# Expert stage of a Perceiver block: deeper look-ahead, and gate and up weights loaded per slot tile

**Profiler page.** The page is one execution under the profiler, slowest core; times in us unless marked ns, Lnnn a source line. Parts: engine busy times, 40 slices in busy tenths (PEclk is TensorE's granted clock), DMA queues, the critical chain, the costliest instruction groups (busy, mean ns, idle before and its releaser), DMA issues.

```text
span 251.7 us, 6373 instructions
## 1 busy us (share of the span) xinstructions
PE 216.5 (86%) x2091; PEld 175.7 (70%) x2091; DVE 154.5 (61%) x515; ACT 138.3 (55%) x420; POOL 120.4 (48%) x256
## 2 busy tenths in 40 slices
PE   6889999999999999997769951779998998887970
PEld 6667877777777777775536641379898888787970
DVE  2688778686868777776373878343545555443812
ACT  2388878799898979898233321144344344443300
POOL 2744663646374744424544231546555666564303
PEclk9799999999999999999999995699999999999996
DMA  6696050322319100000000007021111111121052
GB/s 194 237 339 227 5 196 15 113 98 62 151 21 328 31 4 3 1 4 0 3 0 1 3 0 171 21 42 34 33 33 37 32 40 40 37 32 33 12 167 85
DMA packets 12610, 18.17 MB, mean 72 GB/s; under 512 B 1824, under 2 KB 8228, under 8 KB 12579
## 3 DMA queue, kind: packets, MB, share of 16 engines
q1 hardware_dynamic: 10738, 14.64, 18.1%
q0 software_dynamic: 1408, 2.58, 4.5%
q10 hardware_dynamic: 432, 0.54, 0.6%
HBM read 14.07 MB, written 4.01 MB: 72 GB/s over the span
## 4 chain that ended last, share of the span: by engine, by line
PE 69%; DVE 11%; DMA 5%; issue 5%; another core or an unknown queue 3%; POOL 2%; ACT 2%; POOLq 1%; DVEq 0%; SPq 0%; ACTq 0%
PE bank L903 14%; PE bank L751 11%; PE bank L741 9%; PE bank L723 8%; PE bank L781 7%; PE bank L913 7%; PE bank L725 6%; DMA pt_sb<-planes 2%; PE bank L758 2%; DMA vec_sb<-vectors 1%; DVE stats L967 1%; PE bank L832 1%; DVE at_slot L1199 1%; DMA slot_sb<-table,slot_row 1%
## 5 line engine op out<-in xcount | busy, mean ns | idle before, releaser
L601 ACT ACTIVATE p_sb<-bank,neg_max 128x257 f32<-128x257 f32 x128 | 59.1, 475 | 16.9 <-DVE neg_max L1042 16.9
L903 PE MATMUL bank<-slot_ft,w_now 128*128 128x128 f32 x368 | 48.2, 278 | 8.0 <-issue 7.7
L903 PEld LDWEIGHTS bank<-slot_ft,w_now 128*128 128x128 f32 x368 | 44.6, 192 | 9.8 <-issue 9.3
L1042 DVE TENSOR_REDUCE neg_max<-bank 128x1 f32<-128x257 f32 x128 | 46.7, 418 | 6.6 <-PE bank L741 6.1
L610 ACT ACTIVATE pt_sb<-bank 128x512 f32<-128x512 f32 x64 | 35.0, 612 | 0.3 <-PE bank L751 0.3
L535 POOL DMA_INDIRECT planes<-y_sb,y_row x21 | 21.3, 1013 | 28.1 <-DVE slot_meta L1218 18.7
L751 PE MATMUL bank<-ident,p_sb 128*128 128x128 f32 x256 | 33.3, 273 | 0.8 <-ACT pt_sb L610 0.8
L1264 DVE TENSOR_TENSOR hid_ft<-silu_sb,bank 128x512 f32<-128x512 f32 x23 | 15.8, 687 | 28.2 <-remote 9.7
L455 POOL TENSOR_TENSOR o_half<-o_masked 128x64 f32<-128x64 f32 x32 | 10.2, 320 | 46.5 <-DVE o_masked L1071 46.5
L652 ACT ACTIVATE slot_ft<-bank 128x128 f32<-128x128 f32 x23 | 6.4, 278 | 44.7 <-PE bank L892 41.5
L751 PEld LDWEIGHTS bank<-ident,p_sb 128*128 128x128 f32 x256 | 28.9, 141 | 1.4 <-ACT p_sb L601 1.1
(11 more groups left out here) (178 smaller groups left out, 313.6 us busy)
## 6 DMA issues: line engine op xcount, KB each, us to landing
w_sb<-w SPq DMA_DIRECT2D x8, 512.0 KB, 4.6
ctx_sb<-ctx_keys SPq DMA_DIRECT2D x7, 512.0 KB, 3.7
wo_sb<-wo SPq DMA_DIRECT2D x8, 256.0 KB, 4.8
table<-rows_tok SPq DMA_DIRECT2D x2, 520.0 KB
planes<-zero_rows SPq DMA_DIRECT2D x2, 512.0 KB, 6.9
pt_sb<-planes SPq DMA_DIRECT2D x4, 256.0 KB, 5.4
out<-norm_tok SPq DMA_DIRECT2D x2, 256.0 KB, 2.3
x_tok<-x SPq DMA_DIRECT2D x1, 448.0 KB, 5.0
```

The lines of the kernel that those rows point to most:

```text
L601: act.activation(p_sb[b % 2][:, g, :], s_bank[g][:, 0:SKV], ACT.Exp, bias=neg_max[b % 2][:, g:g + 1], accum_out=sum_last[:, 0, b, g:g + 1] ...
L903: last = pe.matmul(bank[2 * m + s % 2][:, tile(c)], w01_now[s % 2][:, m, tile(c)], slot_ft[s % 2][:], start=True, stop=True)
L1042: dve.tensor_reduce(neg_max[b % 2][:, g:g + 1], s_bank[g][:, 0:SKV], AX.X, ALU.max, negate=True).then_inc(max_ready, 1)
```

**Old kernel.**

| | before |
|---|---|
| median of 3 runs | 253.5 us (251.35 to 254.19) |
| the profiled execution | 253.44 us, span 251.7 us |
| expert stage, 162.3 to 237.2 us of the span | 74.9 us |
| busy in that stage: PE, DVE, ACT, POOL | 65.57, 36.01, 29.93, 40.68 us |
| DMA in that stage | 35 GB/s, 15% of the 16 engines |
| granted TensorE clock in that stage | 1.00 of full |
| PE idle before L903 in that stage, ended by "issue" | 7.7 us in 10 times |
| POOL idle before L535 in that stage | 18.7 us (by DVE slot_meta L1218), 6.5 us (by DVE y_sb L1247) |
| load of 512 KB of weights, issue to landing (during the attention) | 4.6 us |

**Computes.**

```python
def ffn(inputs, gate_kernel, w0, w1, wo):       # inputs = layernorm(x), 1024 tokens, D = 128
    gate_logits = inputs @ gate_kernel          # E = 8
    weights, selected = jax.lax.top_k(gate_logits, 2)
    weights = softmax(weights)
    # for each token and each of its two experts e, F = 512:
    #   hidden = silu(inputs @ w0[e]) * (inputs @ w1[e])
    #   out   += weight * (hidden @ wo[e])
    ...
x = x + ffn(...)
```

**Change tried.**

- The gate and up weights are no longer kept in SBUF. SyncE loads both halves of the tile's expert from memory into one of three `w01_now` buffers, once `tile_expert` is known; the load of tile s waits until the up half of tile s-3 is done. The copies on ScalarE and VectorE are gone.
- Slots are turned two tiles ahead instead of one (`slot_ft` in three buffers, tiles 0 and 1 turned before the first product), and the output product runs two tiles behind instead of one (`hid_ft` in three buffers) until tile STORED = 21, where two are made.
- `tile_expert` is worked out by GpSimd, with a sign by ScalarE, instead of by VectorE.
- The gather of tile s+6 still follows the scatter of tile s (`SLOT_BUFS` = 6, `Y_BUFS` = 4 as before).

```diff
+AHEAD = 3
-        slot_ft = [sb(f"slot_ft{n}", [128, 128]) for n in range(2)]
+        slot_ft = [sb(f"slot_ft{n}", [128, 128]) for n in range(AHEAD)]
-        w01_now = [sb(f"w01_now{n}", [128, 2, F]) for n in range(2)]
-        hid_ft = [sb(f"hid_ft{n}", [128, FC, 128]) for n in range(2)]
+        w01_now = [sb(f"w01_now{n}", [128, 2, F]) for n in range(AHEAD)]
+        hid_ft = [sb(f"hid_ft{n}", [128, FC, 128]) for n in range(AHEAD)]
...
+        def outputs(s):
+
+            if s < 2:
+                return range(0)
+            return range(s - 2, s - 1) if s < STORED else range(STORED - 2, STORED) if s == STORED else range(s - 1, s)
...
-            sp.dma_start(w01_sb[:, 0, :, :], w01[0]).then_inc(expert_in, 16)
...
-                sp.dma_start(w01_sb[:, i, :, :], w01[i]).then_inc(expert_in, 16)
...
+            sp.wait_ge(tile_expert_ready, 1)
+            for s in range(SLOT_TILES):
+                expert = sp.value_load(tile_expert[0:1, s:s + 1], min_val=0, max_val=E - 1)
+                if s >= AHEAD:
+
+                    sp.wait_ge(up_half_done, s - AHEAD + 1)
+                sp.dma_start(w01_now[s % AHEAD][:], w01[bass.ds(expert, 1), :, :, :].rearrange("e p m f -> p (e m) f")
+                             ).then_inc(w01_in[s % AHEAD], 16)
...
+            pool.wait_ge(first_ready, 1)
+            own(pool.tensor_tensor(end_tile[:], first_tile[:], n_tiles[:], ALU.add))
+            se = [1, SLOT_TILES, E - 1]
+            pool.tensor_tensor(tile_after[:], tile_no[0:1, 0:SLOT_TILES].unsqueeze(2).to_broadcast(se),
+                               end_tile[0:1, 0:E - 1].unsqueeze(1).to_broadcast(se), ALU.subtract).then_inc(after_ready, 1)
+            pool.wait_ge(signs_ready, 1)
...
+            pool.tensor_scalar(tile_expert[:], tile_expert_f[:], 0.5, 0.5 * (E - 1), ALU.mult, ALU.add
+                               ).then_inc(tile_expert_ready, 1)
...
-            act.wait_ge(expert_in, 32 * E)
-            act.wait_ge(tile_expert_ready, 1)
-            gate_weights(0)
+            act.wait_ge(after_ready, 1)
+            act.wait_ge(consts_ready, 11)
+            act.activation(tile_after[:], tile_after[:], ACT.Sign, bias=half_tile[0:1, :]).then_inc(signs_ready, 1)
             slot_features(0)
+            slot_features(1)
             for s in range(SLOT_TILES):
-                if s + 1 < SLOT_TILES:
-                    slot_features(s + 1)
                 act.wait_ge(gate_half_done, s + 1)
...
-                if s + 1 < SLOT_TILES:
-                    gate_weights(s + 1)
+                if s + 2 < SLOT_TILES:
+                    slot_features(s + 2)
...
             turn_slots(0)
+            turn_slots(1)
             for s in range(SLOT_TILES):
...
-                if s + 1 < SLOT_TILES:
-                    turn_slots(s + 1)
+                if s + 2 < SLOT_TILES:
+                    turn_slots(s + 2)
                 half_hidden(s, 1)
-                if s >= 1:
-                    project(s - 1)
+                for done in outputs(s):
+                    project(done)
...
-            up_weights(0)
             keep_meta(0)
+            keep_meta(1)
             for s in range(SLOT_TILES):
-                if s + 1 < SLOT_TILES:
-                    keep_meta(s + 1)
-                    up_weights(s + 1)
+                if s + 2 < SLOT_TILES:
+                    keep_meta(s + 2)
                 dve.wait_ge(silu_ready, s + 1)
                 dve.wait_ge(up_half_done, s + 1)
-                if s >= 2:
-
-                    dve.wait_ge(y_done, s - 1)
+                if s >= AHEAD:
+
+                    dve.wait_ge(y_done, s - AHEAD + 1)
...
-                if s >= 1:
-                    weigh_output(s - 1)
+                for done in outputs(s):
+                    weigh_output(done)
```

More of the change, by code:

```diff
@@ L159, in build @@
         slot_row = sb("slot_row", [128, SLOT_TILES], U32)
-        tile_after = sb("tile_after", [1, SLOT_TILES, E])
+        tile_after = sb("tile_after", [1, SLOT_TILES, E - 1])
         tile_expert_f = sb("tile_expert_f", [1, SLOT_TILES])
@@ L164, in build @@
         empty_row = sb("empty_row", [128, ROW])
-        w01_sb = sb("w01_sb", [128, E, 2, F])
+        half_tile = sb("half_tile", [128, 1])
         wo_sb = sb("wo_sb", [128, E, FC, D])
@@ L217, in build @@
             sem(n) for n in ("token_no_ready", "zero_ready", "planes_cleared", "late_at_ready", "late_spread"))
-        gate_w_ready, up_w_ready, y_done, y_ready = (
-            sem(n) for n in ("gate_w_ready", "up_w_ready", "y_done", "y_ready"))
+        y_done, y_ready, ends_ready, after_ready, signs_ready = (
+            sem(n) for n in ("y_done", "y_ready", "ends_ready", "after_ready", "signs_ready"))
+        w01_in = [sem(f"w01_in{n}") for n in range(AHEAD)]
         pool_step, dve_step = sem("pool_step"), sem("dve_step")
@@ L238, in build @@
                              "gamma_ready", "u_x1_ready"))
+        first_ready = sem("first_ready")
         logits_done, top_ready, top_w_ready, chosen_ready, ranks_done = (
@@ L402, in expert_constants @@
                 pool.memset(ones[:], 1.0).then_inc(consts_ready, 1)
+                pool.memset(half_tile[:], 0.5).then_inc(consts_ready, 1)
                 own(pool.memset(before[:], 1.0))
@@ L518, in gather @@
                                         ).then_inc(slot_in[s % SLOT_BUFS], 16)
+            pool.wait_ge(first_ready, 1)
[4 more added lines that the diff above has]
+            pool.wait_ge(signs_ready, 1)
+            own(pool.tensor_tensor(tile_after[:, :, 0:3], tile_after[:, :, 0:3], tile_after[:, :, 3:6], ALU.add))
+            own(pool.tensor_tensor(tile_after[:, :, 0], tile_after[:, :, 0], tile_after[:, :, 6], ALU.add))
+            own(pool.tensor_tensor(tile_after[:, :, 1], tile_after[:, :, 1], tile_after[:, :, 2], ALU.add))
+            own(pool.tensor_tensor(tile_expert_f[:], tile_after[:, :, 0], tile_after[:, :, 1], ALU.add))
+            pool.tensor_scalar(tile_expert[:], tile_expert_f[:], 0.5, 0.5 * (E - 1), ALU.mult, ALU.add
+                               ).then_inc(tile_expert_ready, 1)
             pool.wait_ge(in_tile_ready, 1)
@@ L648, in slot_features @@
                 act.wait_ge(slot_turned, s + 1)
-                if s >= 2:
[L651 to L661, removed]
-            act.wait_ge(expert_in, 32 * E)
-            act.wait_ge(tile_expert_ready, 1)
-            gate_weights(0)
+                if s >= AHEAD:
+                    act.wait_ge(up_half_done, s - AHEAD + 1)
+                act.activation(slot_ft[s % AHEAD][:], bank[7][:, 0:128], ACT.Copy).then_inc(slot_ft_ready, 1)
+            act.wait_ge(after_ready, 1)
+            act.wait_ge(consts_ready, 11)
+            act.activation(tile_after[:], tile_after[:], ACT.Sign, bias=half_tile[0:1, :]).then_inc(signs_ready, 1)
             slot_features(0)
+            slot_features(1)
             for s in range(SLOT_TILES):
-                if s + 1 < SLOT_TILES:
-                    slot_features(s + 1)
                 act.wait_ge(gate_half_done, s + 1)
@@ L861, in _ @@
             pe.wait_ge(chosen_ready, 1)
-            pe.wait_ge(consts_ready, 10)
+            pe.wait_ge(consts_ready, 11)
             for t in range(NT):
@@ L897, in half_hidden @@
                     pe.wait_ge(slot_ft_ready, s + 1)
-                pe.wait_ge((gate_w_ready, up_w_ready)[m], s + 1)
+                    pe.wait_ge(w01_in[s % AHEAD], 16 * (s // AHEAD + 1))
                 if s >= 2:
@@ L902, in half_hidden @@
                 for c in range(FC):
-                    last = pe.matmul(bank[2 * m + s % 2][:, tile(c)], w01_now[s % 2][:, m, tile(c)], slot_ft[s % 2][:],
+                    last = pe.matmul(bank[2 * m + s % 2][:, tile(c)], w01_now[s % AHEAD][:, m, tile(c)], slot_ft[s % AHEAD][:],
                                      start=True, stop=True)
@@ L912, in project @@
                 for c in range(FC):
-                    last = pe.matmul(bank[5][:, 0:D], hid_ft[s % 2][:, c, :],
+                    last = pe.matmul(bank[5][:, 0:D], hid_ft[s % AHEAD][:, c, :],
                                      wo_sb[:, bass.ds(expert[s], 1), c, :].rearrange("p e d -> p (e d)"),
@@ L928, in _ @@
             pe.wait_ge(tile_expert_ready, 1)
-            pe.wait_ge(expert_in, 32 * E)
+            pe.wait_ge(expert_in, 16 * E)
             expert = {}
@@ L1164, in _ @@
             own(last)
-            dve.wait_ge(consts_ready, 10)
+            dve.wait_ge(consts_ready, 11)
             te = [128, NT, E]
@@ L1179, in _ @@
             own(dve.tensor_tensor(square[:], n_tiles[:].unsqueeze(1).to_broadcast(ee), expert_before[:], ALU.mult))
-            own(dve.tensor_reduce(first_tile[:], square[:], AX.X, ALU.add))
+            dve.tensor_reduce(first_tile[:], square[:], AX.X, ALU.add).then_inc(first_ready, 1)
+            dve.wait_ge(first_ready, 1)
             dve.wait_ge(ranks_done, 2)
@@ L1205, in _ @@
                               ).then_inc(slot_row_ready, 1)
```

(19 more changed lines are left out.)

**Effect.** Change in run time: +6.9%.

The change made the kernel slower: 273.8 us median of 10 runs (269.07 to 280.01) against 253.3 us for the kernel before (10 runs), ratio 1.069 with a 95% interval of 1.059 to 1.080. The profiled execution took 271.43 us, span 269.6 us.

What follows compares the result with a forecast made beforehand. The gather's round trip over two rounds was taken to bound the expert stage: 17 x 3.6 + 6 x 2.8 = 78 us, +1.4 gives 79.4 against 74.9, about +1.5 for VectorE stalls; kernel 259.5 us, 252 to 267 in 8 of 10 cases.

Steps and rivals of the forecast that it cites:

- the side on which the time ends: Whole kernel: slower by over 1% given 0.70, within 1% 0.13, faster by over 1% 0.17.
- The trip: Expert stage, gather of tile s+6 after output s: 6.6 to 7.5 us for two rounds, 3.3 to 3.75 us per round.
- turn, up half and output product: TensorE's part of the gather loop in the expert stage: 1.9 us.
- weighing: Expert stage: output weighed 0.6 to 1.5 us after its product, VectorE doing the round's hidden product first.
- The landing: Expert stage: a gather of slots lands 2.5 us after its start.
- a few tenths: Expert stage: weight loads of 512 KB per tile beside the loop add a few tenths of a us per round.
- a pace of 3.6 us: Expert stage: the gather loop with weight loads takes 3.6 us per round, for 17 rounds.
- the six remaining rounds: Expert stage: six of 23 tiles outside the gather loop take 2.8 us each, from TensorE's products and turn.
- The start: Expert stage, first round: it also waits for the second gather, which starts 1.55 us after the first, +1.4 us.
- The hoped-for gain: Expert stage: if the trip fits two rounds, TensorE runs at about 2.9 us per tile, kernel about 247 us; faster 0.17.
- stalls of VectorE: Expert stage: VectorE's stalls now enter the gather loop undamped, about +1.5 us.

Runs made afterwards that it cites:

- the look-ahead alone: Kernel before with slots turned two tiles ahead and outputs two behind, weights still copied from SBUF: 263.3 us, ratio 1.034 to the kernel before.

**Why the prediction was right in the cause and wrong in the size.**

**The cause, stated outright.** The gather of tile s+6 is issued only after output s has been weighed and scattered. Making the output product one tile later and turning one tile earlier cuts the time between that moment and the moment the tile is wanted by two rounds. The trip (landing, turn and up half, weighing, scatter, gather, landing) takes 7.8 us at best and 8.2 on average and has only two rounds, so each tile takes 4.1 us where it took 3.35. Eight gather buffers instead of six, alone, brought 273.8 us back to 252.4 us. This was forecast, and so was the side on which the time ends.

**Every step of the trip but one was sized right.** The forecast had 1.9 us for turn, up half and output product, 0.6 to 1.5 for weighing, 0.3 to the scatter and 1.3 to the gather, 4.1 to 5.0 together; the changed kernel's timeline has 2.9 us from landing to scatter and 1.3 from there to the gather, 4.2 together, while the clock is full.

**The landing was mis-sized: this is the step that failed.** It was taken as 2.5 us, with "a few tenths" per round for the weight loads, in a pace of 3.6 us. In the changed kernel the gathers that were waited for landed after 3.4 to 4.4 us, median 3.7. Two parts can be told apart:

- The 2.5 us came from a kernel in which almost nothing waited for a gather, and its minimum, median and maximum there were the same number. The same row says 2.5, 2.5 and 2.5 for the changed kernel too, so it was blind to what was to be priced. In the kernel before with the look-ahead alone, without loads, the landings that were waited for took 2.5 to 3.6 us, median 2.9.
- The loads of 512 KB per tile add the rest, to 3.7 from 2.9, or from the 3.1 that the changed kernel itself shows without them. Without them it took 262.0 instead of 273.8 us (ratio 1.034 instead of 1.069), while with eight buffers leaving them out made no measurable difference. By the Trainium skill, "DMA: Bandwidth & Descriptors", section "Issuing engines are not separate DMA queues", DMAs run on the same 16 engines and interleave whichever engine started them; the landings agree, 2.9 us at 33 GB/s and 3.7 us with the weight stream beside them. How the loads delay some gathers and not others (three were there within 2.7 us) was not followed up.

The pace came out at 4.12 instead of 3.6 us; over the 17 rounds of the forecast that is 17 x 0.52 = 9 us of the 12 us between 259.5 forecast and the 271.4 of the profiled execution (14 to the median). The forecast also took the six remaining rounds at 2.8 us; no kernel here went below 3.1 to 3.2, which is another 6 x 0.4 = 2.4 us.

**A term was missing: the clock.** Its cost is part of the 4.12. Waiting for a gather leaves TensorE busy about half of the time (1.74 of 3.70 us), and after several such waits the granted clock of the next stretch was 0.64 to 0.69 of full, part of it at 1.2 GHz. From landing to scatter such a round took 3.7 us instead of 2.9. It happened after three of the eight waits between 176 and 242 us; after another, with TensorE busy 1.62 of 3.60 us, the clock stayed at 1.00, and which waits bring it down stays open. The three trips with the low clock took 8.4 to 9.2 us, the five others 7.8 to 8.3, so the clock cost about 2 us of these eight trips and the landing the larger part. The kernel before, and the changed one with eight buffers, had 1.00 there. The Trainium skill, "TensorE: Matmul & The Clock Gate", section "Part 1: The HAM clock gate", says that the array's clock is gated by how busy it has lately been, between 1.2 and 2.4 GHz; the rows agree. The look-ahead alone, also waiting for gathers but for 1.4 us at most, kept 1.00 between 176 and 236 us.

**The start was sized right.** The forecast gave 1.4 us for waiting on the second gather. From first gather to first scatter the stretch grew by 3.3 us, but one round of that is only the later output product. With the output product put back to one tile behind, which leaves the waiting on the second gather as it is, the stretch grew from 11.3 to 12.7 us, by 1.4. That the first gather itself began 1.9 us later in the profiled execution says little: in the profiled executions of the other variants it began between 159.2 and 162.8 us, in no order that fits their edits.

**The hoped-for gain did not exist either.** The forecast held that, with the trip fitting, the kernel would take about 247 us, because TensorE stood about 9 us for the weight copies. With the trip fitting it took 252.4 us (eight buffers) or 252.7 us (output one behind), no less than before (ratios 0.999 and 0.997). TensorE's idle time in front of the gate half was gone, but with eight buffers it now waited 5.6 us for the weighed output between 176 and 236 us (1.2 before), and the pace went only to 3.2 to 3.3 us per tile. Why this pace holds with and without copies and loads stays open. One reading is that the true time of the products is above the 2.8 us that their modelled ends add up to, and that the idle time shown is partly an effect of this. The trace with eight buffers speaks for it: VectorE's product of the halves stood 23.2 us in nine waits for which the profile finds no cause. One of them ended at 206.15 us, when ScalarE's half had been done since 204.41 and TensorE's, by its modelled end, since 204.76. No run was made to test it. That stalls of VectorE entered the loop undamped (about +1.5 us in the forecast) was not isolated either.

**What to carry to other kernels.**

In a pipeline with a ring of buffers, every stage that is made to run later or earlier takes its rounds out of the trip that refills a buffer: count the rounds from "buffer released" to "buffer wanted" after the change, and add buffers with the look-ahead. A latency read where nothing waits is a poor price for it once something does; take bounds from a waited-for transfer, or add a margin, above all when the change also puts bulk traffic on the same DMA engines. A row that gives the same number three times over may be no measurement of the wait at all. And a bulk load whose own arrival is never waited for can still cost 9 to 12 us through someone else's latency.

**What the runs showed of the hardware.**

- The weight stream was not waited for itself but went with later landings of a small gather beside it: where the gather was waited for, 2.9 us (kernel before with the look-ahead) and 3.1 us (changed kernel) median without the stream, 3.7 us with it. Three gathers beside the stream were still there within 2.7 us.
- After a stretch with TensorE busy 1.74 of 3.70 us, part of the next one ran at 1.2 GHz (granted clock 0.64); after another with 1.62 of 3.60 us busy the clock stayed at 1.00, as it did throughout in the look-ahead alone, whose waits were 1.4 us at most.
- Loading 512 KB of weights from memory for each tile, at 184 GB/s beside the products, cost nothing measurable with three buffers for the weights and eight for the gathers: 252.4 us with all loads and 250.8 us with three, ratios 0.999 and 0.998.
